# A vision tower on one core: attention's output product is associated the other way

**Trace summary.** How to read it: one execution, slowest core, us unless ns; L and a number is a source line. 1 busy time by engine, 2 the same in 40 slices (tenths; PEclk the granted TensorE clock), 3 DMA queues, 4 the chain that set the end, 5 groups by cost and what they waited for, 6 DMA issues and landing times.

```text
span 620.7 us, 12329 instructions
## 1 busy us (share of the span) xinstructions
PE 552.9 (89%) x4597; PEld 440.2 (71%) x4597; DVE 406.5 (65%) x904; ACT 266.6 (43%) x593; POOL 211.7 (34%) x298
## 2 busy tenths in 40 slices
PE   4915997885889999999999999999999999977997
PEld 4815983664756877788678868876888687855876
DVE  6798542245868874977398649865975695577632
ACT  2634454432563644365245524551554255234320
POOL 3099703112463521452135222523242323043100
PEclk9968897997989999999999999999999999977999
DMA  8901241010000001000100010000000000000000
GB/s 252 265 3 35 55 87 19 0 18 1 1 6 15 1 1 35 0 3 1 39 2 1 2 35 1 2 1 17 2 1 1 18 1 1 2 17 2 1 18 17
DMA packets 29916, 15.12 MB, mean 24 GB/s; under 512 B 18536, under 2 KB 28448, under 8 KB 29856
## 3 DMA queue, kind: packets, MB, share of 16 engines
q1 hardware_dynamic: 29856, 14.30, 9.1%
HBM read 10.11 MB, written 4.19 MB: 23 GB/s over the span
## 4 chain that ended last, share of the span: by engine, by line
PE 62%; DVE 18%; ACT 7%; issue 6%; POOL 6%; DMA 1%; SPq 0%; DVEq 0%; ACTq 0%; POOLq 0%
PE bank L1527 17%; PE bank L1535 14%; PE bank L1709 6%; PE bank L1519 4%; PE bank L1554 3%; PE bank L1491 3%; PE bank L1742 3%; DVE arena L1280 2%; PE bank L1617 2%; PE bank L1431 2%; PE bank L1426 2%; POOL arena L656 2%; DVE arena L1307 2%; DVE arena L1299 2%; PE bank L1693 1%
## 5 line engine op out<-in xcount | busy, mean ns | idle before, releaser
L1527 PE MATMUL bank<-arena,weightsT 128*128 128x256 f32 x640 | 148.5, 384 | 0.7 <-ACT arena L785 0.7
L1535 PE MATMUL bank<-weightsT,arena 128*128 128x256 f32 x576 | 137.4, 389 | 4.1 <-DVE arena L1217 2.6
L1527 PEld LDWEIGHTS bank<-arena,weightsT 128*128 128x128 f32 x640 | 118.7, 190 | 23.3 <-issue 6.3
L1535 PEld LDWEIGHTS bank<-weightsT,arena 128*128 128x128 f32 x576 | 110.0, 194 | 24.4 <-issue 4.1
L727 POOL TENSOR_TENSOR arena<-arena,xT 128x512 f32<-128x512 f32 x40 | 46.6, 1191 | 101.0 <-DVE arena L1280 101.0
L1341 DVE COPY_PREDICATED arena<-above,bank 128x256 f32<-128x256 int32 x128 | 46.0, 438 | 29.1 <-ACT arena L1002 29.0
L1002 ACT ACTIVATE arena<-bank 128x256 f32<-128x256 f32 x128 | 38.7, 388 | 37.0 <-PE bank L1709 37.0
L1280 DVE SCALAR_TENSOR_TENSOR arena<-bank,vec,arena 128x256 f32<-128x256 f32 x80 | 33.6, 478 | 31.7 <-PE bank L1617 26.6
L1491 PE MATMUL bank<-arena 128*64 128x32 f32 x1024 | 34.8, 235 | 20.6 <-POOL arena L656 19.9
L686 POOL TENSOR_SCALAR shift<-meanvar 128x2 f32<-128x2 f32 x24 | 4.8, 202 | 136.2 <-DVE meanvar L1184 136.2
L1491 PEld LDWEIGHTS bank<-arena 128*64 128x64 f32 x1024 | 34.5, 153 | 21.1 <-issue 21.1
(11 more groups left out here) (199 smaller groups left out, 927.9 us busy)
## 6 DMA issues: line engine op xcount, KB each, us to landing
generated_tokens<-out_sb SPq DMA_DIRECT2D x16, 128.0 KB, 2.6
tokens_in<-generated_tokens SPq DMA_DIRECT2D x16, 128.0 KB, 2.9
out<-out_sb SPq DMA_DIRECT2D x8, 256.0 KB, 2.1
arena<-in_x SPq DMA_DIRECT2D x2, 512.0 KB, 4.9
arena<-in_L_attn_qkv_w SPq DMA_DIRECT2D x1, 768.0 KB, 8.3
arena<-in_L_ffn_w_gate SPq DMA_DIRECT2D x1, 768.0 KB, 8.7
arena<-in_L_ffn_w_up SPq DMA_DIRECT2D x1, 768.0 KB, 10.5
arena<-in_L_ffn_w_down SPq DMA_DIRECT2D x1, 768.0 KB, 9.9
```

What stands on the lines that cost most here:

```text
L1527: last = mm(bank2(b)[:, ft, :], w(name, kt, c0 + ft * P, P), x[:, kt, :], start=(kt == 0), stop=(kt == FT - 1))
L1535: last = mm(bank2(b)[:, tt, :], x(kt, tt), w(name, kt, 0, D), start=(kt == 0), stop=(kt == kts - 1))
```

**Old kernel.**

| | before |
|---|---|
| median of three runs | 620.86 us (620.57 to 622.29) |
| the profiled execution's own time | 622.41 us |
| its span in the profile | 620.7 us |
| TensorE busy, matmuls and transposes | 552.9 us (89%) |
| VectorE busy | 406.5 us (65%) |
| ScalarE busy | 266.6 us (43%) |
| GpSimd busy | 211.7 us (34%) |
| mean granted TensorE clock | 0.956 |

**Task.**

```python
def _L0_attn_ref(x, norm_w, norm_b, qkv_w, qkv_b, proj_w, proj_b):
    ...
    qkv = h @ qkv_w.T + qkv_b
    q, k, v = (qkv[..., 0, :], qkv[..., 1, :], qkv[..., 2, :])
    w = jax.nn.softmax(jnp.einsum('ncq,nck->nqk', q, k * scale), axis=2)
    a = jnp.einsum('nqk,nck->ncq', w, v)
    a = a.reshape(B, L, D)
    return a @ proj_w.T + proj_b + x
```

**Modification.** The step "probsT" (four transposes on TensorE and a copy on ScalarE) is gone, and "attT" with it. A step "probs" on VectorE scales the exponentials by the reciprocal sums, and a step "joined" on TensorE multiplies the probabilities, as they lie, with the projection weights; ScalarE copies that product out, and "attn_out" multiplies the values with it. Attention uses one PSUM result less per image, and a third skipped bank is put into the loop's list. The lists of the loop and of the drain have a new order; the list of the fill keeps its order under the new names.

```diff
@@ -74,35 +74,36 @@
 
 
 
-HALF = [("ff", "yT"), ("mix", "mixA"), ("next", "qk"), ("mix", "low"), ("ff", "head_var"), ("mix", "mixB"),
-        ("next", "scores"), ("ff", "head_root"), ("ff", "head_norm"), ("mix", "decay"), ("next", "vT"),
-        ("skip", "skip0"), ("mix", "value"), ("next", "probsT"), ("mix", "query"), ("ff", "gatedT"), ("next", "attT"), ("ff", "mix_out"),
-        ("mix", "key"), ("mix", "factors"), ("mix", "gate"), ("next", "attn_out"), ("ff", "apply4"), ("mix", "keys"),
-        ("ff", "xT2"), ("skip", "skip1"), ("mix", "state"), ("mix", "blocks0"), ("next", "apply2"), ("ff", "gate_up0"), ("next", "xT0"),
-        ("mix", "values"), ("mix", "blocks1"), ("ff", "gate_up1"), ("early", "norm0"), ("next", "ffn_kr"),
-        ("mix", "blocks2"), ("next", "ffn_v"), ("mix", "blocks3"), ("ff", "gate_up2"), ("early", "apply1"),
-        ("early", "apply0"), ("early", "base"), ("mix", "y0"), ("mix", "y1"), ("next", "apply3"), ("next", "xT1"),
-        ("mix", "y2"), ("mix", "y3"), ("ff", "down"), ("next", "lowrank"), ("early", "hT")]
+HALF = [("mix", "mixA"), ("skip", "skip0"), ("ff", "yT"), ("next", "qk"), ("mix", "low"), ("ff", "head_var"),
+        ("skip", "skip2"), ("mix", "mixB"), ("next", "scores"), ("ff", "head_root"), ("next", "vT"), ("next", "probs"),
+        ("ff", "head_norm"), ("mix", "value"), ("mix", "decay"), ("next", "joined"), ("mix", "key"),
+        ("next", "attn_out"), ("ff", "gatedT"), ("mix", "query"), ("mix", "factors"), ("next", "apply2"),
+        ("ff", "mix_out"), ("mix", "gate"), ("skip", "skip1"), ("mix", "keys"), ("next", "xT0"), ("mix", "state"),
+        ("mix", "blocks0"), ("early", "norm0"), ("ff", "apply4"), ("next", "ffn_kr"), ("mix", "values"), ("ff", "xT2"),
+        ("mix", "blocks1"), ("next", "ffn_v"), ("early", "apply1"), ("ff", "gate_up0"), ("mix", "blocks2"),
+        ("next", "apply3"), ("ff", "gate_up1"), ("early", "apply0"), ("early", "hT"), ("next", "xT1"),
+        ("mix", "blocks3"), ("ff", "gate_up2"), ("mix", "y0"), ("next", "lowrank"), ("mix", "y1"), ("early", "base"),
+        ("mix", "y2"), ("mix", "y3"), ("ff", "down")]
 MIXES = {"mixA": (0, 1, 2), "mixB": (3, 4)}
 FILL = [("norm0", 0), ("apply1", 0), ("apply0", 0), ("hT", 0), ("norm0", 1), ("qk", 0), ("base", 0), ("scores", 0),
-        ("vT", 0), ("probsT", 0), ("apply1", 1), ("attT", 0), ("apply0", 1), ("hT", 1), ("attn_out", 0), ("vT", 1),
-        ("apply2", 0), ("qk", 1), ("base", 1), ("xT0", 0), ("scores", 1), ("ffn_kr", 0), ("probsT", 1), ("ffn_v", 0),
-        ("attT", 1), ("apply3", 0), ("attn_out", 1), ("xT1", 0), ("apply2", 1), ("xT0", 1), ("lowrank", 0),
+        ("vT", 0), ("probs", 0), ("apply1", 1), ("joined", 0), ("apply0", 1), ("hT", 1), ("attn_out", 0), ("vT", 1),
+        ("apply2", 0), ("qk", 1), ("base", 1), ("xT0", 0), ("scores", 1), ("ffn_kr", 0), ("probs", 1), ("ffn_v", 0),
+        ("joined", 1), ("apply3", 0), ("attn_out", 1), ("xT1", 0), ("apply2", 1), ("xT0", 1), ("lowrank", 0),
         ("mixA", 0), ("ffn_kr", 1), ("low", 0), ("mixB", 0), ("decay", 0), ("key", 0), ("value", 0), ("query", 0),
         ("factors", 0), ("ffn_v", 1), ("gate", 0), ("keys", 0), ("state", 0), ("blocks0", 0), ("values", 0),
         ("blocks1", 0), ("apply3", 1), ("norm0", 2), ("blocks2", 0), ("xT1", 1), ("apply1", 2), ("blocks3", 0),
         ("y0", 0), ("y1", 0), ("apply0", 2), ("lowrank", 1), ("y2", 0), ("y3", 0), ("base", 2), ("hT", 2)]
-DRAIN = [("yT", 6), ("mixA", 7), ("low", 7), ("head_var", 6), ("mixB", 7), ("decay", 7), ("value", 7), ("key", 7),
-        ("query", 7), ("factors", 7), ("keys", 7), ("head_root", 6), ("head_norm", 6), ("state", 7), ("blocks0", 7),
-        ("gate", 7), ("gatedT", 6), ("values", 7), ("blocks1", 7), ("mix_out", 6), ("blocks2", 7), ("blocks3", 7),
-        ("y0", 7), ("apply4", 6), ("y1", 7), ("y2", 7), ("y3", 7), ("xT2", 6), ("yT", 7), ("head_var", 7),
-        ("head_root", 7), ("head_norm", 7), ("gate_up0", 6), ("gate_up1", 6), ("gate_up2", 6), ("gatedT", 7),
+DRAIN = [("mixA", 7), ("yT", 6), ("low", 7), ("head_var", 6), ("mixB", 7), ("decay", 7), ("query", 7), ("key", 7),
+        ("factors", 7), ("head_root", 6), ("value", 7), ("keys", 7), ("head_norm", 6), ("state", 7), ("blocks0", 7),
+        ("gate", 7), ("values", 7), ("gatedT", 6), ("blocks1", 7), ("mix_out", 6), ("blocks2", 7), ("blocks3", 7),
+        ("y0", 7), ("y1", 7), ("y2", 7), ("apply4", 6), ("y3", 7), ("xT2", 6), ("yT", 7), ("head_var", 7),
+        ("head_root", 7), ("head_norm", 7), ("gate_up0", 6), ("gate_up1", 6), ("gatedT", 7), ("gate_up2", 6),
         ("mix_out", 7), ("apply4", 7), ("down", 6), ("xT2", 7), ("gate_up0", 7), ("gate_up1", 7), ("gate_up2", 7),
         ("down", 7)]
 
 RESULTS = {"norm0": 0, "base": 0, "values": 0, "head_var": 0, "head_root": 0, "head_norm": 0,
            "apply0": 0, "apply1": 0, "apply2": 0, "apply3": 0, "apply4": 0, "hT": 1, "qk": 2, "vT": 1, "scores": 1,
-           "probsT": 1, "attT": 1, "attn_out": 1, "xT0": 1, "ffn_kr": 2, "ffn_v": 1, "xT1": 1, "lowrank": 1,
+           "probs": 0, "joined": 1, "attn_out": 1, "xT0": 1, "ffn_kr": 2, "ffn_v": 1, "xT1": 1, "lowrank": 1,
            "mixA": 3, "mixB": 2, "low": 1, "key": 1, "value": 1, "gate": 1, "decay": 2, "query": 1, "factors": 0,
            "keys": 1, "state": 1, "blocks0": 4, "blocks1": 4, "blocks2": 4, "blocks3": 4,
            "y0": 0, "y1": 0, "y2": 0, "y3": 0, "yT": 0, "gatedT": 1, "mix_out": 1,
@@ -147,7 +148,7 @@
 NB = 8
 RING = 7
 Y_BANK = 7
-SKIPS = ("skip0", "skip1")
+SKIPS = ("skip0", "skip1", "skip2")
 START = {"first": 4, "loop": 0, "tail": 0, "last": 0}
 FIRST, USES = {}, {}
 for _seg, _steps in SEGMENTS.items():
@@ -306,7 +307,7 @@
 
         H, XN, TN, N0, BASE = 0, 1, 29, 21, 31
 
-        HTs, QK, VT, EX, PT, AT_ = 13, 15, 17, 18, 19, 20
+        HTs, QK, VT, EX, PR, JOINT = 13, 15, 17, 18, 19, 20
         XR, XK, RELU, KSQ, TANH, GATED, MID = 22, 23, 24, 25, 26, 27, 28
 
         DX, XM, TMP, XF, XXX, ZT = 5, 6, (7, 4), 8, 13, 14
@@ -384,7 +385,7 @@
         rstd_ready = [sem(f"rstd_ready{u}") for u in range(2 * STREAMS)]
         normed = [sem(f"normed{u}") for u in range(2 * STREAMS)]
 
-        for name, n in [("base_ready", 1), ("h_ready", 1), ("max_ready", 1),
+        for name, n in [("base_ready", 1), ("h_ready", 1), ("max_ready", 1), ("probs_ready", 1),
                         ("x_turned", 1), ("xk_ready", 1), ("ksq_ready", 1),
                         ("xm_ready", 1), ("mixed", NMIX),
                         ("tanh_g", 1), ("cs_ready", 1), ("csb_ready", 1), ("cf_ready", 1), ("cb_ready", 1),
@@ -1024,7 +1025,7 @@
                       "apply2": normed_by(2, MID, TN), "apply3": normed_by(3, H, XN), "apply4": normed_by(4, HF, XN4),
                       "hT": h_transposed,
                       "vT": lambda p: affine(p, VT, "vT", 0, ACT.Identity, "v_bias"), "scores": scores,
-                      "probsT": copied("probsT", PT), "xT0": turned, "ffn_kr": ffn_kr,
+                      "joined": copied("joined", JOINT), "xT0": turned, "ffn_kr": ffn_kr,
                       "xT1": transposed("xT1"), "lowrank": lowrank, "low": low, "value": copied("value", VV),
                       "gate": gate, "keys": copied("keys", KTM),
                       "decay": decay, "factors": factors,
@@ -1204,24 +1205,22 @@
                 vc.tensor_scalar(smax[u][:, 2:4], smax[u][:, 0:2], -QK_SCALE, None, ALU.mult)\
                   .then_inc(at("max_ready", p.g)[0], 1)
 
-            def attT(p):
+            def probs(p):
 
                 u = p.u
                 b, v = p.result("scores")
                 dve.wait_ge(emptied[b], v)
                 chain_.link(p, vc.reciprocal(ssum[u][:, 2:4], ssum[u][:, 0:2]))
-                b, v = p.result("attT")
+                for qt in range(FT):
+                    last = vc.tensor_scalar(two(u, PR)[:, qt, :], two(u, EX)[:, qt, :], ssum[u][:, 2 + qt:3 + qt],
+                                            None, ALU.mult)
+                last.then_inc(at("probs_ready", p.g)[0], 1)
+
+            def attn_out(p):
+                u = p.u
+                b, v = p.result("attn_out")
                 dve.wait_ge(full[b], v)
                 dve.wait_ge(*at("base_ready", p.g))
-                for qt in range(FT):
-                    last = vc.tensor_scalar(two(u, AT_)[:, qt, :], bank2(b)[:, qt, :], ssum[u][:, 2 + qt:3 + qt],
-                                            None, ALU.mult)
-                last.then_inc(emptied[b], 1)
-
-            def attn_out(p):
-                u = p.u
-                b, v = p.result("attn_out")
-                dve.wait_ge(full[b], v)
                 vc.tensor_tensor(slot(u, MID), banks[b][:, :], slot(u, BASE), ALU.add).then_inc(emptied[b], 1)
                 dve.wait_ge(emptied[b], v)
                 moments(p, 2, two(u, MID))
@@ -1409,7 +1408,7 @@
                 dve.wait_ge(out_free[p.u], p.j * 16 + 16)
```

(72 more changed lines are left out.)

**Effect.** New time over old: 0.9856, so faster.

| | before | after |
|---|---|---|
| median | 620.95 us (6 runs, 619.3 to 625.56) | 611.93 us (6 runs, 610.41 to 615.01) |
| ratio, 95% interval | | 0.9856 [0.9817, 0.9894] |
| profiled execution, its span | 622.41 us, 620.7 us | 615.01 us, 613.1 us |

What follows compares the result with a forecast made beforehand. The prediction took TensorE to bound the loop. Savings of 3.9 us in the loop, about 0.6 in the fill and half a microsecond in the drain made about 5 us: 620.9 to 615.9 us, range 610.5 to 620.2.

Steps and rivals of the forecast that it cites:

- TensorE bounds the loop, and work off its queue counts unless a new wait takes its place: Loop: TensorE busy 69.27 of 70 us, so work removed from its queue saves its own length if no new wait comes.
- A wait there is worth little: Loop: shortening a TensorE wait gains little, since only 0.7 us of 70 is idle.
- Four transposes are worth 0.65 us per image: TensorE, attention: removing four transposes saves 0.65 us in each of eight images, 5.2 us in all.
- the term of the loop: Full loop: six or so images count whole, 3.9 us saved.
- The fill gains 0.6 us: Fill: the attention chain is one TensorE step shorter, about 0.6 us for the two images there.
- from behind the matmuls to ahead of them: VectorE, attention: the scaling (two, 0.88 us) only changes its place relative to the matmuls; no gain was assigned.
- The drain gains half a microsecond: Drain: no attention there, only a new order, taken as half a microsecond gained.
- The way to slower: TensorE waits 1.2 us per image for VectorE's scaling: 9.6 us back, giving 625.3 us; slower by over 0.3%: chance 0.13.

**Why the prediction was right in its direction and short by almost half.**

**What made the kernel faster** is three separate gains, and the 9 us of the times come in these parts in the two profiles. In the fill, the stretch with the first images, the second image's softmax scaling no longer needs a product of TensorE and is done in a time in which VectorE had been idle: 86.8 to 83.1 us. In the loop the transposes and a wait ahead of them are gone, and the list is new: 359.2 to 357.2 us (355.6 in another profile of the same loop). In the drain only the list is new: 77.0 to 74.6 us. Whether the new association pays at all depends on where the scaling stands in VectorE's list. With the new association and the old lists the kernel took 652.2 us, since VectorE came to the scaling only behind the decay's 4.4 us; with that one step ahead of the decay it took 615.9, and with all new lists 611.9.

**TensorE bounds the loop, and work off its queue counts unless a new wait takes its place: right.** TensorE was busy 68.8 of 70 us after, and a steady half (the time from one image's output to the next) fell from 59.4 to 58.7 us. "A wait there is worth little" was too general. A new wait cost its whole length, and more: in the kernel of 652.2 us TensorE idled 4.45 us in each half, and then ran the matmuls of probabilities times projection in 3.4 us instead of 1.8 at a granted clock of 0.51. VectorE's queue let nothing pass: ScalarE's exponentials were done at 392.1 us, and the scaling began at 399.4, right behind the decay. The Trainium skill's page "Perfetto Trace Analysis" (Tensor Engine Instruction (MATMUL, LD_WEIGHTS)) says that VectorE is a strict first-in, first-out queue; the trace agrees, by these 7.3 us.

**Four transposes are worth 0.65 us per image: mis-sized, and the term of the loop with it.** The 0.66 us were the length that their records have in a chain of waits, the 0.62 us their busy time. In TensorE's stream the next group starts 0.43 to 0.49 us after a group of four where no wait follows. Put back into the change with nothing reading them, they made a half some 0.24 us longer, 1.4 us in six halves where 3.9 had been forecast. The matmuls that then follow them take 0.1 us less than they do at the head, and the remaining 0.1 us is not explained. A group's record of 0.66 us overlapped its successor by 0.17. The Trainium skill's page "Perfetto Trace Analysis" (same section) says that the end of a TensorE instruction is computed by the profiler and not observed, which agrees with that overlap.

The loop's total is near the forecast all the same: 2.0 us in this profile and 3.6 in the other, against 3.9. That is luck, as it is not the transposes alone. In the kernel before TensorE also idled 0.3 to 0.5 us ahead of them in each image, 1.9 us in five, until ScalarE had copied the values out of PSUM; this wait went with them. The prediction priced such a wait at little. It and the 0.24 us make about 0.6 us a half, by an estimate from these figures; with the old list and only the scaling moved ahead of the decay a steady half was 58.9 us, 0.5 shorter than before. That kernel's loop took 357.4 us (355.9 and the 1.5 us of one step, lowrank, that the old list has behind the stretch's end), so about half of the 3.6 us came with the loop's new list.

**The fill gains 0.6 us: wrong, and the largest miss.** The prediction counted one step of TensorE less in the chain of two images. Measured are 3.7 us, and with the transposes put back the fill was still 82.4. What counted was the other thing that the prediction named only as a neutral move, the scaling "from behind the matmuls to ahead of them". Before, the second image's scaling needed the product of probabilities and values, and stood behind the first image's feed-forward output (ffn_v) in VectorE's queue. VectorE idled 4.5 us ahead of ffn_v, and TensorE then idled 2.0 us until the scaling was done. In the change the scaling is done in VectorE's idle time. With this one step moved behind ffn_v again the fill took 86.0 us; the kernel then took 618.2 us, 6 more than the change, of which the fill explains only 3.

**The drain gains half a microsecond: too little.** In four profiles with the old list it took 75.8 to 77.0 us, in four with the new one 73.4 to 74.6. With that list alone put into the kernel before, the time was 619.7 us, ratio 0.9961 [0.9945, 0.9977]. The granted clock is at most a part of the reason, and which of the moved steps does it stays open.

**The way to slower** that the prediction named, TensorE waiting for the scaling in VectorE's ordered queue, is real and was priced too low. With the scaling behind the decay a half took 5.9 us more than with it ahead (64.8 and 58.9), where the prediction had put the wait at 1.2, and the kernel was 30 us slower than before, not 4. In the change what is left of it is a wait of about 0.5 us in a steady half and of 1.7 us where the loop turns.

The two spans differ by 7.6 us and the medians by 9.0. The half at the loop's turn, 62.2 us in this profile of the change and 60.6 in the other, would make up that difference; whether the faster executions of the change have the shorter one no run shows.

**What to carry to other kernels.**

Where a change frees a small step from a matmul's result, look first at where it then stands in its engine's ordered queue, and what stands ahead of it: here that place was worth 36 us in the loop and 3 in the fill, the removed transposes 1.4 in the loop. Price removed TensorE work by the start-to-start distance in its stream, not by the length of its records or of its piece in a chain of waits, and add the wait that stands ahead of it.

**What the runs showed of the hardware.**

Scaling a 128x256 float32 tile by a per-partition scalar took VectorE 350 ns from SBUF and 480 ns from PSUM. The Trainium skill's page "VectorE: DVE Perf Modes" (The perf-mode tier table; Why PSUM operands drop a tier) says that a PSUM operand holds float32 to the single rate while SBUF allows such an operation the double one; the direction agrees, the measured factor for this small tile is 1.37.

After a wait of 4.45 us, TensorE's next matmuls were granted 0.51 of the clock; waits of about 0.5 us in the steady halves of the change left it at 1.00. The length of the wait alone did not decide it. Where the loop turns, after 1.7 us, the next matmuls had 0.50 in one profile and 1.00 in another of the same loop; and in the fill with the late scaling they had 1.00 after 3.47 us.
